# Two graph layers on eight cores: where the last stores are waited for, and which engine finishes which head of the last batch

## What was changed

The semaphore that counts stores is now shared by both blocks. SyncE no longer waits for the last stores at the end of the fast block; it waits after it has read the flag, and if the flag were set every engine would wait for them first. In the closing batch GpSimd does head 0 and then head 1 (divide, then add), and no longer head 2. VectorE divides and finishes head 2 itself, after all 32 step tiles, and adds head 1's exp part there too; the last head is finished by the same helper, and `close` is ordered anew.

```diff
+CLOSING_STORES = 4
+
+def stores_counted(batches):
+    return (batches - 1) * 32 + CLOSING_STORES * 16
...
             over_batches(prepare, 2, main, finish)
             store_closing()
-            sp.wait_ge(stored, (B - 1) * 32 + len(CLOSING_STORES) * 16)
...
                 if closing(b):
-                    for h in range(H - 1):
+                    for h in range(H - 2):
                         divide(b, h)
-                        if h >= 1:
-                            add_relu(h - 1)
-                if closing(b):
-                    add_relu(H - 2)
+                        add_relu(h)
...
                 def grow_closing(h):
-                    if h == H - 1:
-                        act.wait_ge(last_divided, 1)
+                    if h >= H - 2:
+                        act.wait_ge(last_divided, h - H + 3)
                     else:
                         act.wait_ge(closing_divided, h + 1)
                     nc.scalar.activation(closing_exp[:, :, h, :], attended[:, :, h, 0:F], ACT.Exp).then_inc(closing_grown, 1)
-                    if h < H - 1:
+                    if h < H - 2:
...
-                    if h >= 1 and t == 5:
+                    if h >= 1 and t == 5 and not (closing(b) and h == H - 1):
                         invert(b, h - 1)
-                    if closing(b) and h >= 2 and t == 6:
-                        add_closing(h - 2)
+                    if closing(b) and h == 2 and t == 6:
+                        add_closing(0)
+                if closing(b):
+                    invert(b, H - 2)
+                    finish_closing(H - 2)
+                    add_closing(1)
                 if closing(b):
                     dve.drain()
                     for t in range(RT):
...
-                if closing(b) and h < H - 1:
+                if closing(b) and h < H - 2:
                     last.then_inc(closing_inverted, 1)
...
+            def finish_closing(h):
+                own = closing_out[:, :, h, :]
+                dve.drain()
+                nc.vector.scalar_tensor_tensor(own, attended[:, :, h, 0:F], 0.0, x1_by_head[:, :, h, :], ALU.max, ALU.add)
+                dve.wait_ge(closing_grown, h + 1)
+                dve.drain()
+                nc.vector.scalar_tensor_tensor(own, closing_exp[:, :, h, :], 1.0, own, ALU.min, ALU.add)
+
             def close():
+                finish_closing(H - 1)
                 nc.vector.tensor_reduce(least[:], attended[:, :, :, F], AX_XY, ALU.min)
-                own = closing_out[:, :, H - 1, :]
-                add_closing(H - 2)
-                dve.wait_ge(closing_grown, H)
-                nc.vector.scalar_tensor_tensor(own, closing_exp[:, :, H - 1, :], 1.0, x1_by_head[:, :, H - 1, :], ALU.min, ALU.add)
-                dve.drain()
-                at = slice(CHECK_AT[3], CHECK_AT[4])
-                nc.vector.tensor_scalar(seen[:, at], least[:], TINY, None, ALU.is_le)
-                nc.vector.scalar_tensor_tensor(own, attended[:, :, H - 1, 0:F], 0.0, own, ALU.max, ALU.add)
-                dve.drain()
-                nc.vector.tensor_tensor(worst[:, at], worst[:, at], seen[:, at], ALU.max)
+                dve.drain()
+                note_least()
...
         def when_flagged(eng, program):
             raw = eng.value_load(flag_sb[0:1, 0:1])
             with eng.If(raw > 0):
+                eng.wait_ge(fast_stored, stores_counted(B))
                 program(eng)
...
         @block.sync
         def _(sp):
             when_flagged(sp, sync_program)
+            sp.wait_ge(fast_stored, stores_counted(B))
```

More of the change, by code:

```diff
@@ L29, with fast_path @@
 NEG_INF = -1e9
-def fast_path(nc, x_tiles, xT_halves, adjT, adjT_halves, gates, bias, W, WT_tiles, a_tiles, a_src, out, flag_sb):
+CLOSING_STORES = 4
+def stores_counted(batches):
+    return (batches - 1) * 32 + CLOSING_STORES * 16
+def fast_path(nc, x_tiles, xT_halves, adjT, adjT_halves, gates, bias, W, WT_tiles, a_tiles, a_src, out, flag_sb, stored):
     B, _, RT, D = x_tiles.shape
@@ L224, in row_ps @@
             return ps[0:H, ROW_BANKS[pair], 0:2 * P]
-        CLOSING_STEP = RT // 4
-        CLOSING_STORES = range(0, RT, CLOSING_STEP)
+        CLOSING_STEP = RT // CLOSING_STORES
         SRC_BANK = 4
@@ L263, in fast_path @@
         adj_in = [sem(f"adj_in{n}") for n in range(RT)]
-        stored = sem("stored")
         out_free = sem("out_free")
@@ L434, in store_closing @@
             def store_closing():
-                for t0 in CLOSING_STORES:
+                for t0 in range(0, RT, CLOSING_STEP):
                     cut = slice(t0, t0 + CLOSING_STEP)
@@ L1637, in _, with general_path @@
             nc.vector.tensor_copy(flag_sb[:], ps[0:1, 0, 0:1])
-def general_path(nc, x, xT, adj, gates, bias, W, a_src, a_dst, out, flag_sb):
+def general_path(nc, x, xT, adj, gates, bias, W, a_src, a_dst, out, flag_sb, fast_stored):
     B, N, D = x.shape
@@ L2009, in build @@
 def build(nc, x, xT, adj, adjT, x_tiles, xT_halves, adjT_halves, gates, WT_tiles, a_tiles, bias, W, a_src, a_dst, out):
-    with nc.sbuf_tensor("flag_sb", [1, 1], I32) as flag_sb:
-        fast_path(nc, x_tiles, xT_halves, adjT, adjT_halves, gates, bias, W, WT_tiles, a_tiles, a_src, out, flag_sb)
-        general_path(nc, x, xT, adj, gates, bias, W, a_src, a_dst, out, flag_sb)
+    with nc.sbuf_tensor("flag_sb", [1, 1], I32) as flag_sb, nc.semaphore("stored") as stored:
+        fast_path(nc, x_tiles, xT_halves, adjT, adjT_halves, gates, bias, W, WT_tiles, a_tiles, a_src, out, flag_sb, stored)
+        general_path(nc, x, xT, adj, gates, bias, W, a_src, a_dst, out, flag_sb, stored)
 def kernel(x, adj, L0_gnn_a0, L0_gnn_a1, L0_gnn_a2, L0_gnn_a3, L0_gnn_bias, L1_gnn_W, L1_gnn_a_src, L1_gnn_a_dst):
```

## What the kernel has to compute

```python
def reference(x, adj, a0, a1, a2, a3, bias, W, a_src, a_dst):
    # layer 0: sigmoid of leaky scores (chosen by adj) times x, plus bias
    x = _layernorm(x + _L0_gnn_ref(x, adj, a0, a1, a2, a3, bias))
    # layer 1, H = 4 heads of F = 64
    Wh = (x @ W).reshape(B, N, H, F)
    e_src = einsum('bnhf,hf->bnh', Wh, a_src); e_dst = einsum('bjhf,hf->bjh', Wh, a_dst)
    e = leaky_relu(e_src[:, :, None, :] + e_dst[:, None, :, :], 0.2)
    alpha = softmax(where((adj > 0)[..., None], e, -1e9), axis=2)
    Hout = elu(einsum('bijh,bjhf->bihf', alpha, Wh)).reshape(B, N, H * F)
    return _layernorm(x + Hout)
```

## Where the time went without the edit

| | us |
|---|---|
| median of 3 runs (lowest to highest) | 257.86 (255.91 to 267.58) |
| profiled execution, its time | 258.45 |
| span of its slowest core (of 8: 252.4 to 256.7) | 256.7 |
| TensorE busy | 216.4 (84%) |
| VectorE busy | 199.2 (78%) |
| ScalarE busy | 185.8 (72%) |
| GpSimd busy | 66.6 (26%) |

### One profiled run, no edit

The page is one execution under the profiler, slowest core; times in us unless marked ns, Lnnn a source line. Parts: engine busy times, 40 slices in busy tenths (PEclk is TensorE's granted clock), DMA queues, the critical chain, the costliest instruction groups (busy, mean ns, idle before and its releaser), DMA issues.

```text
span 256.7 us, 7412 instructions; the slowest of 8 cores (252.4 to 256.7 us)
## 1 busy us (share of the span) xinstructions
PE 216.4 (84%) x3052; PEld 179.7 (70%) x3052; DVE 199.2 (78%) x461; ACT 185.8 (72%) x287; POOL 66.6 (26%) x94
## 2 busy tenths in 40 slices
PE   8496598999998889997998979999999999798000
PEld 8254277888664789997886658877679999798000
DVE  1664559985758999999979769986689999986960
ACT  1678479885584999895599996776689999791030
POOL 5312226445400000000017377543000020406030
PEclk9977799999999999999999999999999999999755
DMA  5999100500499000000000000002200000000031
GB/s 117 264 309 312 71 0 4 165 4 0 157 275 366 26 3 3 3 5 0 4 4 3 0 0 3 0 7 78 84 0 6 3 3 3 3 4 3 0 118 52
DMA packets 7521, 15.75 MB, mean 61 GB/s; under 512 B 795, under 2 KB 3132, under 8 KB 7228
## 3 DMA queue, kind: packets, MB, share of 16 engines
q1 hardware_dynamic: 7340, 15.24, 19.1%
q10 hardware_dynamic: 144, 0.00, 0.0%
HBM read 13.15 MB, written 2.10 MB: 59 GB/s over the span
## 4 chain that ended last, share of the span: by engine, by line
PE 41%; DVE 19%; issue 11%; ACT 10%; DVEq 7%; POOL 4%; DMA 2%; ACTq 2%; POOLq 1%; SPq 0%
PE ps L1126 12%; PE ps L1011 7%; PE ps L1130 5%; PE ps L975 5%; PE ps L1045 4%; DVE weights L1424 4%; DMA x_cols<-in_xT_halves 2%; PE ps L1040 2%; DVEq L1311 2%; DVE weights L1419 1%; ACT edge L672 1%; ACT alpha L823 1%; DVE edge_rhs L1451 1%; PE ps L997 1%; DVE weights L1299 1%
## 5 line engine op out<-in xcount | busy, mean ns | idle before, releaser
L1126 PE MATMUL ps<-step_rhs,weights 128*128 128x130 f16 x1024 | 82.8, 219 | 4.8 <-DVE weights L1424 4.6
L1126 PEld LDWEIGHTS ps<-step_rhs,weights 128*128 128x128 f16 x1024 | 63.5, 97 | 6.8 <-DVE weights L1424 3.4
L1130 PE MATMUL ps<-edge_rhs,edge 128*128 128x65 f16 x768 | 67.2, 193 | 0.0
L823 ACT ACTIVATE alpha<-weights,dst_steep 128x1024 bf16<-128x1024 f32 x58 | 62.6, 1137 | 6.1 <-DVE weights L1424 5.4
L1130 PEld LDWEIGHTS ps<-edge_rhs,edge 128*128 128x128 f16 x768 | 58.9, 97 | 0.0
L1011 PE MATMUL ps<-x_parts,weights 128*128 128x256 f16 x384 | 45.0, 274 | 2.5 <-DVE x_rows L1309 2.5
L515 POOL TENSOR_TENSOR values<-alpha,values 128x896 f16<-128x896 f32 (+7 forms) x15 | 19.2, 1278 | 90.1 <-ACT alpha L660 71.9
L1011 PEld LDWEIGHTS ps<-x_parts,weights 128*128 128x128 f16 x384 | 37.2, 99 | 7.3 <-issue 2.8
L1424 DVE TENSOR_TENSOR weights<-alpha,edge 128x1024 f16<-128x1024 bf16 x58 | 39.3, 699 | 0.6 <-ACT alpha L823 0.6
L975 PE MATMUL ps<-cols_hi,gated_hi 128*128 128x512 f16 (+3 forms) x44 | 11.5, 346 | 8.6 <-ACT gated_hi L684 3.6
L722 ACT ACTIVATE step_rhs<-adj_cols,minus_one 128x1024 f16<-128x1024 int32 x16 | 18.2, 1141 | 0.4
(11 more groups left out here) (194 smaller groups left out, 411.2 us busy)
## 6 DMA issues: line engine op xcount, KB each, us to landing
adj_cols<-in_adjT SPq DMA_DIRECT2D x9, 512.0 KB, 11.1
adj_cols<-in_adjT_halves SPq DMA_DIRECT2D x6, 512.0 KB, 13.0
x_cols<-in_xT_halves SPq DMA_DIRECT2D x4, 512.0 KB, 5.3
x_rows<-in_x_tiles SPq DMA_DIRECT2D x2, 1024.0 KB, 12.9
out<-prod_leak SPq DMA_DIRECT2D x2, 512.0 KB, 3.0
out<-x_rows SPq DMA_DIRECT2D x4, 256.0 KB, 2.4
adj_cols<-in_adjT_halves SPq DMA_DIRECT2D x2, 256.0 KB, 11.2
W_ext<-in_W SPq DMA_DIRECT2D x1, 256.0 KB, 14.3
```

The lines of the kernel that those rows point to most:

```text
L823: nc.scalar.activation(above[:, k % RING, :], src_all[:, h, :], ACT.Relu, bias=dst_steep[:, t, h:h + 1], scale=STEEP).then_inc(above_ready, 1)
L1126: last = nc.tensor.matmul(bank[:, at:at + 2 * F1], step[:, n % STEPS, own], step_rhs[:, part, j, h, :], start=(h >= 1 and i % 3 == 0 and j ...
L1130: last = nc.tensor.matmul(bank[:, at + F1:at + 2 * F1], edge[:, j, own], edge_rhs[:, part, j, h, :], start=False, stop=(j == RT - 1 and pa ...
```

## Forecast, written ahead of the run

Bounds in turn: VectorE's step tiles, VectorE's chain after TensorE's last product, the program's end. Gains of 0.7 + 0.45 + 2.0 = 3.15 us from 257.86 gave 254.7 us, range 252.4 to 257.0.

## Measured

The edit saved 0.94% of the run time.

| | before | after |
|---|---|---|
| median of 20 runs (lowest to highest), us | 257.8 (255.91 to 267.58) | 255.38 (254.11 to 267.48) |
| ratio, 95% interval | | 0.9906 (0.9882 to 0.993) |
| span of the slowest core in the profiled execution, us | 256.7 | 253.0 |
| VectorE busy, us | 199.2 | 200.3 |
| GpSimd busy, us | 66.6 | 63.6 |

What follows compares the result with a forecast made beforehand.

Steps and rivals of the forecast that it cites:

- three mechanisms: Closing batch and end: GpSimd no longer delays the last tile, one sum leaves head 3's path, the flag read overlaps the stores.
- three terms: Gains of 0.7 us up to taking head 3, 0.45 us to the second statistics, 2.0 us at the program's end.
- nearly all of 2.2 us is hidden: 2.0 us: Program's end: SyncE's 2.2 us wait for stores would be overlapped by reading the flag and branching, gaining 2.0 us.
- the slower case: About 259 us if GpSimd's moved adds each delayed a needed tile by 1 us or so and stores delayed the flag read.
- The heads up to the taking of head 3: Closing batch: head 3 taken at about 237.45 instead of 238.18, bounded by VectorE and no longer TensorE; 0.7 us gained.
- From head 3 to the second statistics: After head 3's division: one 0.68 us sum leaves the path, small flag operations stand alone on it; about 0.45 us gained.
- GpSimd's add for head 0: Closing batch: it moves some 7 us earlier, from one collision with VectorE into another; taken as even.

## Looking back

### Why the prediction was right in time and too large in its terms

The forecast was 254.7 us (252.4 to 257.0) and slightly faster; 255.38 us was measured. The three mechanisms were the right ones, but each of the three terms was too large: 3.15 us were summed up, and the stretches on which they act became 2.38 us shorter. The errors all have one sign and did not cancel; the time lies in the range because the range reached 2.3 us to either side.

- **Main cause: the end of the program, 1.50 of 2.38 us.** The wait of SyncE for the last stores stood in front of the read of the flag; behind the read, it lies under the 3.7 us in which TensorE gets through its branch over the general program. With this wait moved alone the stretch from the flag's write to the end fell from 8.28 to 6.86 us and no other stretch changed; with the wait alone put back into the changed kernel it was 8.36 us.
- **The mis-sized term here was "nearly all of 2.2 us is hidden: 2.0 us"; 1.50 us came.** The read did start 2.29 us sooner after the flag's write (3.67 to 1.38 us), but the load of the flag then took 1.10 us instead of 0.49, because it ran beside the stores: with stores of 4 partitions instead of 128 it took 0.49 us again. 2.29 - 0.61, less 0.15 us of a longer branch of TensorE and 0.03 us of the rest, is the 1.50 us measured; single cores differ by 0.4 us or more in that branch, so the 0.15 us is no firm figure. The prediction had named a hold-up of the read by the stores only as part of the slower case, and put it on the DMA engines; it happened, and took back about a quarter of those 2.29 us. In the profile before, no packet ran on the core's 16 DMA engines during the load (252.00 to 252.65), so the load itself shows as none of their transfers, and how the stores slow it stays open. The Trainium skill, "DMA: Bandwidth & Descriptors", section "Latency and other measured facts", gives about 600 ns as the floor of a `tensor_load`. The loads of the flag, TENSOR_LOAD in the traces, go below it, with 0.46 to 0.55 us on five engines, and here the measurement decides.
- **The heads up to the taking of head 3: 0.7 us forecast, 0.56 measured.** That the 32nd tile was held up by GpSimd's work, that TensorE would be rid of 0.91 us of waiting, and that VectorE and not TensorE would bound the taking of head 3 was all as forecast. The term was 0.14 us too large by two small amounts. GpSimd's add for head 1, now at 225.51, stretched the 29th tile from 0.69 to 1.06 us, and the 32nd was made 0.1 us later than reckoned (26.86 us after head 0 was taken, which is 232.29 in the times of the profile before, for 232.2). And VectorE's chain from there to the taking of head 3 ran 5.33 us for some 5.25.
- **What in the edit gave this gain: the order of GpSimd's queue.** The prediction named head 2's division ahead of head 1's add as the cause of VectorE's 2.26 us of idle time; whether head 2 had to leave GpSimd for the gain it did not say, and the runs show that this was not needed. Before, head 1's add stood behind head 2's division, which could not start before head 2 was taken. ScalarE had made the relu for that add by 226.52, and the add began at 232.72:

```profile
225.88 0.64 ACT L808 ACTIVATE prod_full<-prod_full 128x512 f32<-128x512 f32 x1
231.34 1.42 POOL L580 TENSOR_TENSOR prod_full<-prod_full,inv_sum 128x512 f32<-128x512 f32 x1 [9.02 <-DVE inv_sum L1548]
232.72 1.27 POOL L562 TENSOR_TENSOR x_rows<-prod_full,x_rows 128x512 f32<-128x512 f32 x1
```

  With GpSimd's add put right behind each division, and head 2 left on GpSimd, head 3 was taken 1.22 us earlier, more than in the change. Giving head 2 to VectorE put its division, its two sums and one of head 1 behind the last tile and cost 0.66 us of that; 0.32 us came back after head 3, where one sum less stands.
- **From head 3 to the second statistics: 0.45 us forecast, 0.32 measured.** One sum of 0.68 us left the path, but the three small flag operations that had stood between other work now stand in a row with drains between them: from the start of the first of them at 240.91 to the statistics at 241.50 they take 0.59 us.
- **GpSimd's add for head 0, which moves some 7 us earlier, was taken as even, and it was.** In its new place it stretches a step tile to 1.77 us and head 1 is taken 1.09 us later; in its old place it had stretched the making of head 3's edge values (1.77 us, now 0.69). The 24th tile starts 17.97 us after head 0 was taken before, 17.98 us after. TensorE's wait for it stays 1.35 us.
- The forecast's slower case, about 259 us, needed GpSimd's moved adds to delay step tiles that TensorE was waiting for. They didn't: TensorE's waits for tiles in the closing batch fell from 2.2 to 1.4 us.

### What to carry to other kernels

A queue that runs in order can hold back work that has long been ready: look for the instruction that stands first in the queue and what it waits for, before moving work to another engine. Here reordering GpSimd's queue alone made the closing batch 1.22 us shorter, and reordering it while moving a head's work to VectorE 0.88 us (0.56 up to head 3 and 0.32 behind it). The order alone together with the moved wait was not run; an estimate from these stretches is 1.22 + 1.50 = 2.7 us, where the change gave 2.4. A wait for stores can go behind a control step that doesn't need the stored data, but what then runs beside the stores has to be priced as it runs beside them (1.10 us for the load of the flag), not as it ran alone (0.49 us).

### What the runs showed of the hardware that was not expected

- A load of one word of SBUF into a register took 0.46 to 0.55 us on each of five engines with no transfer running, and 1.0 to 1.2 us while 256 KB stores were landing, on all eight cores.
- The branch over the general program, which isn't run, is not short on every engine: TensorE's took 3.5 to 3.8 us, a mean of the eight cores, in each kernel. In the profile before, ScalarE and VectorE reached their next instruction 3.6 us or so after branches of 0.05 and 0.07 us, GpSimd 0.2 us after its own:

```profile
L1985 POOLq COMPARE_BRANCH  x1: 45/45/45, 252.5 to 252.5; - x1
L1985 ACTq COMPARE_BRANCH  x1: 50/50/50, 252.5 to 252.5; - x1
L1985 DVEq COMPARE_BRANCH  x1: 72/72/72, 252.7 to 252.7; - x1
...
L1649 POOLq DRAIN  x1: 41/41/41, 252.7 to 252.7; - x1
...
L1649 ACTq DRAIN  x1: 37/37/37, 256.1 to 256.1; - x1
L1649 PEldq DRAIN  x1: 43/43/43, 256.3 to 256.3; - x1
L1649 DVEq DRAIN  x1: 24/24/24, 256.4 to 256.4; - x1
```

  Now that the stores are out of the way, this is what ends last. In this stretch of the profile before (252.65 to 256.5) the only packets on the DMA engines are 4 of the queues named instruction, 0.04 MB; whether the engines wait for these no run here shows, and none tried to shorten the branch.
- In the closing batch a VectorE instruction with two inputs that starts while one of GpSimd's 128x512 divisions or adds runs ended 0.55 us after GpSimd's, although it takes only 0.7 us alone. The timelines show four such cases here: 215.00 after 214.45, 221.19 after 220.64 and 227.63 after 227.08 in the changed kernel, and 231.78 after 231.23 in the kernel before with only the order of GpSimd's queue changed. So it looks as if it waits the other out. In that last kernel the statistics, with one input, ran beside GpSimd's add at their usual 1.64 us. The Trainium skill, "SBUF — State Buffer", section "Who interferes with whom", says that a VectorE instruction with two SBUF inputs and a GpSimd instruction that reads SBUF lock each other out, and that one with at most one such input does not, outside the modes in which VectorE uses two ports. The traces agree for these large instructions, with 1.77 against 0.68 us for a tile and 1.64 us for the statistics beside GpSimd's add and, in the changed kernel, with GpSimd idle. They don't beside a small one: in the profile before, a VectorE sum of two tiles (128x256, at 155.34) that began inside a GpSimd power of 128x1 (154.91 to 155.84) took 0.42 us, its median there; here the measurement decides.
